# Low parts of the samples: from three engines to VectorE alone

### Which function is being tuned?

```
x: (4, 256, 64, 64) float32
x = x + deform_conv(layernorm_over_channels(x))
    # 9 taps a pixel; each tap is a bilinear mix of 4 gathered corners,
    # offsets from another 3x3 convolution; then a (256*9 -> 256) matmul
t = tokens(x); n = layernorm(t)
t = t + n + sum_e combine[:, e] * (gelu(n @ w1[e] + b1[e]) @ w2[e] + b2[e])
x = image(t)
```

### What does the change do?

LOW_PE becomes empty, so that from step 1 on DVE subtracts for all 18 pairs of a step; pairs 0, 8 and 10 move from PE and ACT to DVE. Step 0 keeps the matmuls with the negative identity, and those of the tokens stay too. Each of ACT's evacuations of the convolution's sum into x1 gets a wait on s_init, a semaphore that ACT itself counts up when it has read x1 for the accumulators.

```diff
-LOW_PE = [0, 8, 10]
+LOW_PE = []
 LOW_DVE = [m for m in range(PAIRS) if m not in LOW_PE]
...
             def evacuate(i, h):
                 act.wait_ge(s_conv, PAIRS * i + LAST_PAIR[2 * h + 1] + 1)
+                if not isinstance(i, int) or i >= 1:
+                    act.wait_ge(s_init, 2 * i + h - 1)
                 if isinstance(i, int) and i == 0 and h == 0:
                     act.wait_ge(s_late, 16 * N_LATE)
                 act.activation(x1[:, 2 * h:2 * h + 2, :], bank(2 + h).rearrange("p (j c) -> p j c", c=C),
```

### What does the profiler show before the change?

One profiled execution on the slowest core, in us unless ns is written; L12 is line 12 of the kernel. 1 busy time (PEld: TensorE's weight loads), 2 busy tenths in 40 slices (PEclk: granted clock), 3 DMA queues, 4 the chain that ended last, 5 costly groups with the idle time before them and its releaser, 6 DMA issues.

```text
span 3112.4 us, 73586 instructions
## 1 busy us (share of the span) xinstructions
PE 3012.7 (97%) x22895; PEld 2802.7 (90%) x22895; DVE 2760.4 (89%) x7815; ACT 2105.2 (68%) x3897; POOL 1549.7 (50%) x1166
## 2 busy tenths in 40 slices
PE   6897899999999999999999999999999999999998
PEld 6896799999999999999999999999999999999997
DVE  5787899999999999999999999999999999999984
ACT  5565666766776766766677676676677676667664
POOL 0003655555555555555555555555555555555540
PEclk9898999999999999999999999999999999999999
DMA  8887777777777777777777777777777777767750
GB/s 242 249 241 236 284 229 223 229 236 233 232 232 231 226 234 229 224 232 238 230 232 231 230 226 235 226 225 234 237 230 230 230 229 232 232 222 228 237 162 14
DMA packets 247929, 702.94 MB, mean 226 GB/s; under 512 B 41387, under 2 KB 74947, under 8 KB 247499
## 3 DMA queue, kind: packets, MB, share of 16 engines
q0 software_dynamic: 165888, 604.05, 60.2%
q1 hardware_dynamic: 81995, 98.33, 10.5%
HBM read 647.41 MB, written 54.87 MB: 226 GB/s over the span
## 4 chain that ended last, share of the span: by engine, by line
PE 77%; DVE 11%; issue 6%; SPq 3%; ACT 2%; DMA 1%; DVEq 0%; POOL 0%; ACTq 0%; POOLq 0%
PE ps L1073 22%; PE ps L1088 20%; PE ps L1104 18%; PE ps L1045 9%; DVE samp L804 5%; DVE moe L833 3%; PE ps L1145 2%; SPq L305 2%; PE ps L1000 1%; DVE h_lo L822 1%; PE ps L1157 1%; DVE sT_lo L810 1%; PE ps L1058 1%; PE ps L1014 1%; ACT moe L498 1%
## 5 line engine op out<-in xcount | busy, mean ns | idle before, releaser
L402 POOL DMA_INDIRECT work<-table,set_a x576 | 737.0, 1280 | 895.1 <-DVE samp L804 527.8
L402 POOL DMA_INDIRECT work<-table,set_b x576 | 810.3, 1407 | 564.2 <-DVE samp L804 436.5
L1073 PE MATMUL ps<-cw,sT_hi 128*128 128x256 f32 x4608 | 873.5, 286 | 14.9 <-ACT sT_lo L503 14.9
L584 ACT ACTIVATE sT_hi<-ps 128x512 fp32r<-128x512 f32 x576 | 343.8, 597 | 737.3 <-PE ps L1045 737.1
L1073 PEld LDWEIGHTS ps<-cw,sT_hi 128*128 128x128 f32 x4608 | 743.6, 190 | 57.2 <-ACT sT_lo L503 18.6
L1088 PE MATMUL ps<-tnT_hi,big 128*128 128x512 f32 x2048 | 767.6, 415 | 1.8 <-ACT moe L545 1.8
L1104 PE MATMUL ps<-big,h_hi 128*128 128x256 f32 x4096 | 746.6, 280 | 6.0 <-DVE moe L833 5.9
L804 DVE SCALAR_TENSOR_TENSOR samp<-work,set_a,samp 128x256 f32<-128x256 f32 x1728 | 720.3, 481 | 12.9 <-ACT samp L484 9.6
L804 DVE SCALAR_TENSOR_TENSOR samp<-work,set_b,samp 128x256 f32<-128x256 f32 x1728 | 718.3, 479 | 10.5 <-ACT samp L484 9.2
L1073 PE MATMUL ps<-cw,sT_lo 128*128 128x256 f32 x2304 | 654.2, 284 | 0.0
L1104 PEld LDWEIGHTS ps<-big,h_hi 128*128 128x128 f32 x4096 | 633.8, 188 | 13.1 <-issue 5.4
(11 more groups left out here) (134 smaller groups left out, 3267.0 us busy)
## 6 DMA issues: line engine op xcount, KB each, us to landing
table<-work SPq DMA_DIRECT2D x128, 256.0 KB, 4.3
work<-in_x SPq DMA_DIRECT2D x32, 512.0 KB, 5.3
xc<-in_x SPq DMA_DIRECT2D x32, 512.0 KB, 4.5
out<-moe SPq DMA_DIRECT2D x64, 256.0 KB, 2.8
work<-table,set_a POOLq DMA_INDIRECT x576, 5.3
work<-table,set_b POOLq DMA_INDIRECT x576, 5.9
moe<-in_w SPq DMA_DIRECT2D x2, 2048.0 KB, 9.7
sets<-small SPq DMA_DIRECT2D x27, 90.0 KB, 4.2
```

Source lines behind the costliest of these rows:

```text
L402: pool.indirect_dma_start(out=work[:, n % SLOTS, :], out_offset=None, in_=table_first if first else table_flat, in_offset=bass.IndirectOff ...
L584: act.activation(sT_hi[:, m % 2, :, :, :].rearrange("p q k n -> p (q k n)"), bank(m % 2), ACT.Copy).then_inc(s_shi, 1)
L1073: ins = pe.matmul(ps[:, 2 + j // 2, (j % 2) * C:(j % 2 + 1) * C], h[:, m % 2, q, k, :], cw[:, t, k, part * C:(part + 1) * C], start=False, ...
```

### What were the times without the change?

| | |
|---|---|
| median time | 3113.14 us (3112.21 to 3114.04) |
| profiled execution | 3114.25 us, span 3112.4 us |
| PE busy over the span | 3012.7 us (97%) |
| DVE busy over the span | 2760.4 us (89%) |
| ACT busy over the span | 2105.2 us (68%) |
| PE busy between 1000 and 1600 us | 595.55 of 600 us, granted clock 1.00 |
| DVE busy there | 553.73 of 600 us |
| ACT busy there | 415.19 of 600 us |
| PE matmul with neg for samples (L1058) | 111 times, median 393 ns |
| ACT copy to sT_lo (L503) | 111 times, median 598 ns |
| DVE subtraction to sT_lo (L810) | 465 times, median 686 ns |

### What did the forecast say?

PE bounds the kernel, except each step's first slots, bound by ACT's evacuation and DVE. Pair 0's -0.27 us and some 0.15 lost at pairs 8 and 10 sum to about -0.12 a step, -4 over 31 steps: 3109 us, range 3096 to 3119.

### Faster or slower?

Run time stayed within half a per cent, down by 0.22%.

The changed kernel takes 3107.03 us, median of 12 runs (3104.03 to 3108.87), beside 3113.18 us for the kernel before (3110.99 to 3116.15). The ratio is 0.9978, with a 95% interval of 0.997 to 0.9985: faster by about 0.2%, 6 us.

The account below looks back on a forecast made before the run.

Parts of the forecast that it names:

- What bounds the kernel: Steady stage: PE, busy more than 99%, except each step's first slots, some 15 us through ACT's evacuation, then DVE.
- Pair 0: First slots: evacuation starts about 0.7 us earlier, subtraction costs 0.60 but covers a 0.16 gap; DVE's stretch shortens some 0.27.
- Pairs 8 and 10: PE's stretch: 0.48 us given to PE, but DVE 0.6 us late for pair 10; nothing left, some 0.15 lost.
- Later slots take up pair 10's subtraction: Slots after pair 10: DVE idle of 0.24 to 0.85 us takes the added subtraction.
- The way to slower, 3131 us: Earlier evacuation doesn't come; DVE's first stretch grows 0.45 us a step, +0.6 with pair 10's loss; slower's chance 0.17.
- the way to faster, about 3090 us: At pair 10: PE's wait for samples is absent, so PE keeps its 0.48 us; kernel about 3090 us.
- The sum: Whole step: about -0.12 us, over 31 steps -4 us, giving 3109 us.

### Why was the prediction nearly right?

From step 1 on, the change takes the low parts of three pairs of samples (pairs 0, 8 and 10) from PE and ACT and gives them to DVE. It made the kernel 6 us faster (3113.18 to 3107.03 us), and the forecast was 4 us. The main cause is a sum of three unlike parts, each measured by moving one pair alone, and it comes out small because one of them takes back most of what the others give:

| moved to DVE | step, us | against 86.79 | kernel against before, us |
|---|---|---|---|
| pair 0 alone | 86.50 | -0.29 | -10.0 |
| pair 10 alone | 86.56 | -0.23 | -8.1 |
| pair 8 alone | 87.11 | +0.32 | +9.3 |
| all three, the change | 86.60 | -0.19 | -6.2 |
| pairs 0 and 10 | 86.26 | -0.53 | -16.4 |

- *What bounds the kernel.* The prediction said PE everywhere but in each step's first slots, where the chain of waits runs through ACT's evacuation (its copy of the convolution's sum out of PSUM) and DVE. It held: a matmul taken from PE's stretch gives its time back (pair 10 alone: 0.23 us a step for a matmul that holds PE 0.24 us), and one more subtraction on DVE costs only where DVE had no room.
- *Pair 0, predicted -0.27 us a step.* Measured -0.29 with that pair moved alone. The path was as said: ACT's copy no longer stands ahead of the evacuation, it starts 0.63 us earlier, DVE's wait for it fell from 1.36 to 0.72 us, and the subtraction takes 0.35 us of that back. The prediction had 0.7 for the first, and 0.60 less a gap of 0.16 for the second; both are some 0.1 us too large, and that these errors nearly cancel is luck.
- *The step that was incomplete* is within pair 0: the prediction put the whole gain on the evacuation and DVE. With only the evacuation moved ahead of the copy and no work taken away, a step got 0.21 us shorter and not 0.7: a second chain, from PE's transposes over ACT's GELUs to the normalised tokens, was 0.23 us behind DVE's, and PE then waited 0.24 us for those tokens. In the change the second chain was shorter too: from the convolution's end to the end of the normalised tokens it took 15.43 us, and 15.60 both before and with only the evacuation moved. On that way ACT waited for PE's transposes, and in these slots the change takes one matmul out of PE's queue, which had held it for 0.23 us; so the traces say that this matmul made the room, though no run tried it by itself. The tokens then had 0.10 us to spare, and DVE's gain counted in full. By that estimate a still earlier evacuation could bring no more than about 0.1 us a step.
- *Pairs 8 and 10, predicted to give 0.48 us of PE's time and lose it all and 0.15 more.* Measured one by one: +0.32 and -0.23, a loss of 0.09. Pair 8's subtraction makes DVE late for the samples of pair 10; PE then idles 0.37 us ahead of their transposes, where it had none before, and by start times it loses 0.53 us there. With pair 8 alone left with PE and ACT the wait is gone and the kernel takes 3095.68 us. The prediction had the late samples right; the loss that it put on them was 0.06 us a step too large. Its own numbers, DVE 0.6 us late, 0.3 ahead of PE until then, and PE early by 0.24, make a wait of 0.54 and a loss of 0.06; it rounded them up to 0.6 and some 0.15. The wait came out near that, but by luck in part: DVE was 0.46 us late, since the subtraction filled gaps there, and its lead was 0.25, of which 0.06 goes to the handover to PE.
- *Later slots take up pair 10's subtraction*: so it was; the 0.85 us that DVE idled there had gone, and PE got no further wait.
- *The way to slower, 3131 us, and the way to faster, about 3090 us.* The first needed an evacuation that does not start earlier and DVE's first stretch longer by the new subtraction; the evacuation does start earlier, by 0.6 us. The second needed pair 10's wait to be absent; it was there, and taking it out by leaving pair 8 where it was gives 3096 us.
- *The sum.* -0.12 us a step forecast, -0.19 measured; over 31 steps 4 and 6 us. Both small errors, 0.02 at pair 0 and 0.06 at pairs 8 and 10, point the same way.

The Trainium skill, "Perfetto Trace Analysis", section "Optimization Strategies", asks to keep the matmul engine busy and to work on those engines that block it on the critical path. The runs agree: PE was busy for over 98% of the steady stage in both kernels (595.55 and 593.03 of 600 us), and what it waited for, DVE at pair 10, decided the sign of one pair in three.

The Trainium skill, "VectorE: DVE Perf Modes", section on the TRN2 errata, gives (N+151)/0.96 ns for an fp32 tensor_tensor add of N columns, which makes an estimate of 691 ns for 512. The trace agrees within 1%, with a median of 685 ns for the subtraction. In DVE's queue the subtraction held 0.59 to 0.60 us, from one start to the next, and where DVE had gaps to fill it delayed what came behind it by less, 0.35 us at pair 0 and 0.46 us at pair 8.

### What carries over to other kernels?

When the same piece of work sits at several places of a repeated step, price each place by itself: the same subtraction for the same matmul was worth -0.29, -0.23 and +0.32 us a step here, and a third of the change left out made the rest worth 16.4 us instead of 6.2. Look at each place for two things: how far ahead of its user the engine that receives the work is (DVE was 0.25 us ahead of PE at pair 10, and the new work made it 0.46 us later), and what stands behind the removed instruction in its queue (the evacuation behind the copy). And before counting a chain's full shortening, look for the next chain that ends at the same engine: here it was 0.23 us behind. And take the price of a wait from start to start: the profile's idle time of 0.37 us was 0.53 us of PE's time.
